# Order of the layer's steps: masks behind the feed-forward chunk, statistics and stream copy later on VectorE

### Which function is being tuned?

```python
def _layer(x, wqkv, qs, ksc, wo, lg, lb, w1, b1, w2, b2):
    h = shift_token(x)
    q, k, v = jnp.split(h @ wqkv, 3, axis=-1)
    ...
    q = l2norm(q) * qs
    k = l2norm(k) * ksc
    q, k = rotary_xpos(q, k)
    o = local_attention(q, k, v)        # windows of 64, masked, softmax
    x = x + o @ wo
    h = shift_token(x)
    h = (h - mu) / jnp.sqrt(var + 1e-05) * lg + lb
    a, g = jnp.split(h @ w1 + b1, 2, axis=-1)
    return x + (a * jax.nn.gelu(g)) @ w2 + b2
```

### Which lines change?

In each step "ff_stats" (t = 1; statistics on VectorE) moves from in front of "vals" to behind "vals" and "heads". "masks" moves from right behind "heads" to right in front of "scores", that is behind "up", "down" and "base". In steps with t = 3 "rotsum" (an addition on VectorE) moves in front of "stream" (transposes on TensorE, then a copy on VectorE and one on ScalarE). Nothing is added or removed.

```diff
@@ layer_steps, the loop over the tile steps
-                if t == 1:
-                    yield from of(BLOCKS, ("ff_stats", k))
-                yield from of(NTILES, ("vals", i), ("heads", i + 1), ("masks", i + 1))
+                yield from of(NTILES, ("vals", i), ("heads", i + 1))
                 yield from behind_heads.get(i, ())
                 if t == 0:
                     yield from of(BLOCKS, ("shift", k))
+                if t == 1:
+                    yield from of(BLOCKS, ("ff_stats", k))
                 if t == 2:
                     yield from of(BLOCKS, ("hnT", k))
                 if t == 3:
+                    yield from of(NTILES, ("rotsum", i + 2))
                     yield from of(BLOCKS, ("stream", k + 3))
                 yield from fronts.get(i, ())
                 yield from l1(*{28: ("pre",), 29: ("split", "load"), 30: ("wv",)}.get(i, ()))
-                yield from of(NTILES, ("rotsum", i + 2))
+                if t != 3:
+                    yield from of(NTILES, ("rotsum", i + 2))
                 if t == 1:
                     yield from of(BLOCKS, ("ff_rstd", k))
                 yield from of(NTILES, ("norm", i + 3))
@@
                     yield from of(BLOCKS, ("down", k - 1))
                 if t == 3:
                     yield from of(BLOCKS, ("base", k))
-                yield from of(NTILES, ("scores", i + 1))
+                yield from of(NTILES, ("masks", i + 1), ("scores", i + 1))
                 if i < NTILES - 1:
                     yield from of(BLOCKS * HC, ("to_exp", up))
```

### What did one profiled run look like?

How to read it: one execution, slowest core, us unless ns; L and a number is a source line. 1 busy time by engine, 2 the same in 40 slices (tenths; PEclk the granted TensorE clock), 3 DMA queues, 4 the chain that set the end, 5 groups by cost and what they waited for, 6 DMA issues and landing times.

```text
span 661.2 us, 14695 instructions
## 1 busy us (share of the span) xinstructions
PE 584.9 (88%) x5526; PEld 344.6 (52%) x5526; DVE 513.7 (78%) x919; ACT 369.7 (56%) x586; POOL 301.5 (46%) x254
## 2 busy tenths in 40 slices
PE   3667887899999999999999878887999999998994
PEld 2335655666766766667667547542324324454442
DVE  5886987988789788888888854888877786575783
ACT  0235353476566566674775673423575677635782
POOL 4455463655454545555663841432020011261786
PEclk9779998999999999999999999996799999999998
DMA  8303010010010101010010117070967336215441
GB/s 257 100 17 121 18 26 17 18 23 20 19 33 9 35 17 26 18 25 18 18 26 18 34 44 164 1 147 26 221 187 195 98 98 224 65 37 112 56 65 11
DMA packets 33298, 44.04 MB, mean 67 GB/s; under 512 B 9248, under 2 KB 24652, under 8 KB 32460
## 3 DMA queue, kind: packets, MB, share of 16 engines
q1 hardware_dynamic: 29260, 40.99, 23.8%
q0 software_dynamic: 3968, 2.12, 2.4%
HBM read 27.54 MB, written 8.41 MB: 54 GB/s over the span
## 4 chain that ended last, share of the span: by engine, by line
PE 51%; DVE 25%; issue 11%; POOL 5%; ACT 5%; DMA 2%; POOLq 0%; DVEq 0%; ACTq 0%
PE ps L1634 5%; PE ps L1601 5%; PE ps L1747 5%; PE ps L1610 3%; DVE ssum L1059 3%; DVE smx L1089 3%; PE ps L1833 3%; PE ps L1728 3%; POOL rnorm L659 2%; PE ps L1554 2%; DVE mneg L1291 2%; PE ps L1487 2%; PE ps L1854 2%; DVE region_b L1067 2%; PE ps L1502 2%
## 5 line engine op out<-in xcount | busy, mean ns | idle before, releaser
L659 POOL TENSOR_TENSOR rnorm<-ssum_c,neg_half 128x16 f32<-128x16 f32 x32 | 94.8, 2962 | 101.6 <-DVE ssum_c L1062 100.2
L667 POOL TENSOR_TENSOR region_r<-region_b,region_w 128x512 f32<-128x512 f32 x60 | 77.9, 1319 | 44.6 <-DVE region_b L1067 44.1
L1291 DVE TENSOR_REDUCE mneg<-ps 128x2 f32<-128x1024 f32 x64 | 77.1, 1219 | 16.1 <-PE ps L1728 16.0
L895 ACT ACTIVATE region_r<-ps 128x1024 f32<-128x1024 f32 x64 | 64.6, 1027 | 31.5 <-PE ps L1747 31.4
L788 ACT ACTIVATE region_w<-ps 128x1024 f32<-128x1024 f32 x32 | 32.8, 1026 | 55.9 <-PE ps L1488 55.9
L1487 PE MATMUL ps<-region_w,hT 128*128 128x512 f32 x64 | 37.8, 675 | 15.4 <-DVE region_b L1067 14.5
L764 ACT ACT_TABLE_LOAD x39 | 50.0, 1283 | 1.4 <-PEq L1980 0.7
L624 POOL TENSOR_TENSOR var_eps<-mv,eps 128x4 f32<-128x4 f32 x20 | 4.5, 223 | 96.0 <-DVE mv L1004 96.0
L751 POOL DMA_INDIRECT out<-region_r x24 | 38.4, 1600 | 21.5 <-DMA out<-xr 12.9
L1601 PE MATMUL ps<-region_w 128*114 128x512 f32 x96 | 45.6, 598 | 0.6 <-ACT region_w L805 0.6
L1067 DVE TENSOR_TENSOR region_b<-ps,rnorm 128x1024 f32<-128x1024 f32 x32 | 39.1, 1222 | 8.4 <-POOL rnorm L659 7.4
(11 more groups left out here) (287 smaller groups left out, 1421.2 us busy)
## 6 DMA issues: line engine op xcount, KB each, us to landing
region_w<-in_wx SPq DMA_DIRECT2D x16, 768.0 KB, 4.8
region_b<-region_w SPq DMA_DIRECT2D x56, 130.0 KB, 2.3
parts_dram<-region_b SPq DMA_DIRECT2D x6, 384.0 KB, 2.6
xs_dram<-region_w SPq DMA_DIRECT2D x1, 1548.0 KB, 7.1
region_w<-in_wqkv SPq DMA_DIRECT2D x2, 768.0 KB, 9.1
pts<-xs_dram SPq DMA_DIRECT2D x24, 64.0 KB, 2.0
region_w<-parts_dram SPq DMA_DIRECT2D x3, 384.0 KB, 6.7
region_b<-parts_dram SPq DMA_DIRECT2D x3, 384.0 KB, 7.5
```

The lines of the kernel that those rows point to most:

```text
L659: g.tensor_tensor(rnorm[:, :], ssum_c[n % 2][:, :], neg_half[:, :], ALU.pow).then_inc(S["rnormed"], 1)
L667: g.tensor_tensor(dst, src, tab, ALU.mult).then_inc(S["rot_bb"], 1)
L895: act_(dst, bank(l1_bank[what, b, i], of=2), ACT.Exp).then_inc(T["ex"], 1)
L1291: d.tensor_reduce(mneg[b % 2][:, 2 * i:2 * i + 2], bank(l1_bank[what, b, i], of=2) .rearrange("p (q t) -> p q t", q=2), AX.X, ALU.max, neg ...
```

### What were the times without the change?

| what | value |
|---|---|
| time, median of 3 | 662.52 us |
| the profiled execution's own time | 663.0 us |
| its span in the trace | 661.2 us |
| TensorE (PE) busy | 584.9 us, 88% |
| VectorE (DVE) busy | 513.7 us, 78% |
| ScalarE (ACT) busy | 369.7 us, 56% |
| GpSimd (POOL) busy | 301.5 us, 46% |
| PE busy from 200 to 300 us (tile steps) | 97.22 us of 100 |
| DVE busy from 200 to 300 us | 85.25 us of 100 |
| granted TensorE clock from 200 to 300 us | 1.00 |

### What happened to the run time?

Run time went down by 0.7%.

The changed kernel takes 658.66 us (median of 9 runs, 656.3 to 660.24) against 662.52 us of before (9 runs, 661.16 to 666.25): ratio 0.993, 95% interval 0.991 to 0.9951.

What follows compares the result with a forecast made beforehand. TensorE, busy 97.22 of 100 us in the tile steps, was taken as the bound, with only its idle time to win: 5 - 1.5 + 2 = 5.5 us, 4 us reaching the end, hence 658.5 us, range 654.5 to 662.5.

Steps and rivals of the forecast that it cites:

- Part of the idle time stands in front of the masks; 5 us won, 1.5 us given back.: Tile steps, 100 to 430 us: masks wait 6.5 us for VectorE; 5 us won over 8 blocks, 1.5 us given back.
- With t = 1 nothing fills the gap, and the 0.4 us won turns into a wait of 0.6 us.: Behind heads in t = 1: "up" waits about 0.6 us for ScalarE's copy, using up the 0.4 us won.
- VectorE stands idle 1.09 us for the stream's transposes; the norm ends about 1 us sooner; I count 2 us.: Steps with t = 3: sum put ahead of the stream's copy, norm about 1 us sooner, 2 us won on the projection's wait.
- VectorE's own chain ends late there too: At the projection's wait for the norm: only 2 of 3.4 us counted, since VectorE's chain also ends late.
- The statistics come to nothing.: Steps with t = 1: statistics (0.87 us) moved back, attention output read out earlier but norm later, no net gain.
- The strongest way to the other side: Most steps: "up" waits 0.6 us for ScalarE, maxima 0.1 to 0.2 us later over 32 steps, 665.5 us; slower 0.13.

### Why was the prediction right, and its attribution wrong?

The time was right: 658.5 us were predicted, in a range of 654.5 to 662.5, and 658.66 us were measured. The shares that the parts were given were not right, and two errors made up for each other, which is luck: the masks were to give 3.5 us and gave 1.0, the sum moved ahead of the copy on VectorE (the swap) was to give 2 us and gave 3.8.

(A step runs from one maximum of the scores on VectorE to the next; t is its number modulo 4. Steps 8 to 27 ran at a granted clock of 1.00 in every trace.)

**The main cause** is the rotation's sum moved in front of the stream copy on VectorE in steps with t = 3. With that swap alone the kernel took 655.96 us, ratio 0.9914 (0.9885 to 0.9943), 3.76 us fewer in steps 8 to 27, each step with t = 3 and a stream 11.12 instead of 12.08 us, and t = 0, 1 and 2 untouched. A step with t = 3 that has no stream (step 27) takes 11.12 us in the kernel before too. With the masks moved alone it took 660.91 us, ratio 0.9986 (0.9964 to 1.0007), and with the statistics alone 663.64 us, ratio 1.002.

**"Part of the idle time stands in front of the masks; 5 us won, 1.5 us given back."** This step failed. That a wait of TensorE ended on VectorE 17 times, for 6.5 us, was read off rightly, and the change did remove it. But a wait that goes away only pays if nothing behind it was waiting for something else. Behind the heads "up" and "down" wait for ScalarE's copies, and that wait grew from 0.6 to 6.9 us for "up" alone, with 2.0 us for "down". It grew also where the prediction had the gap filled: to 0.34 us with t = 2 and 0.29 us with t = 3. With the masks moved alone t = 0 got 0.52 us shorter and t = 1 and t = 2 together 0.35 us longer; upon the swap, t = 0 gets only 0.30 us shorter and nothing is left. The only place where the argument held is step 28, where the masks had waited 1.2 us for VectorE: 13.45 us became 12.08 us. Of the 3.5 us predicted, 1.0 us came upon the swap: 36.05 instead of 37.23 us in steps 28 to 30, less 0.19 us in steps 8 to 27 (224.31 against 224.12).

**"With t = 1 nothing fills the gap, and the 0.4 us won turns into a wait of 0.6 us."** The wait came, at 0.78 us, but it isn't what costs: with the masks left behind the heads in t = 1 and 2 the wait was 0.36 us and the step stayed at 10.97 us. In t = 2, where no "up" stands between, the masks in front of the scores cost 0.17 us, and leaving them behind the heads gave it back (11.81 to 11.64 us). That kernel took 654.81 us, against 657.33 us of the change on the same chip; steps 8 to 27 give 0.84 us of that, and the intervals of the two overlap.

**"VectorE stands idle 1.09 us for the stream's transposes; the norm ends about 1 us sooner; I count 2 us."** The mechanism was right, the size too small. The way it was to pay was the projection's wait for the norm; that wait fell by 1.4 us, from 3.4 to 2.0, while the maximum at the end of the step came earlier by 0.96 us each time. The norm starts 1.47 us sooner, not 1, because the idle time was only part of it: the sum behind the copy met an addition of GpSimd. These are the two additions of GpSimd in such a step of the kernel before:

```profile
319.73 1.27 POOL L675 TENSOR_TENSOR region_r<-y,b 128x512 f32<-128x512 f32 x1
321.08 2.13 POOL L679 TENSOR_TENSOR region_r<-region_r,xr 128x512 f32<-128x512 f32 x1
```

and these the same two after:

```profile
316.69 1.28 POOL L677 TENSOR_TENSOR region_r<-y,b 128x512 f32<-128x512 f32 x1
318.04 1.28 POOL L681 TENSOR_TENSOR region_r<-region_r,xr 128x512 f32<-128x512 f32 x1
```

Before, VectorE's sum ran from 320.57 for 1.51 us, into the first addition, and the second addition then took 2.13 us instead of 1.28. After, the sum is over (315.62 + 1.22 = 316.84) about when GpSimd begins, and all take their own time. The Trainium skill, "SBUF — State Buffer", section "Who interferes with whom", says that a VectorE instruction with two SBUF inputs contends with a GpSimd instruction that reads SBUF, that the ports they share are an exclusive lock, and that the order of issue decides who is blocked. The durations agree with it: the sum, which began second, took 0.29 us longer than its 1.22 us, and the second addition, which began during the sum, 0.85 us longer than its 1.28 us. Of the 1.47 us the next maximum gets 0.96 us; then ScalarE's gelu bounds the step (0.42 us of idle time in front of the gated product). The discount for "VectorE's own chain ends late there too" was unfounded: from that maximum on both engines kept the whole gain.

**"The statistics come to nothing."** Right: with the statistics alone the step with t = 1 went from 10.79 to 10.80 us. One irregular step of that trace, 28, took 1.70 us more, because the matmuls of "up" ran in it at a granted clock of 0.50 (3.44 instead of 1.88 us); the instructions ahead of them started when they had before. Why the clock fell there is not known.

**The strongest way to the other side**, masks bare in front of the scores and every maximum 0.1 to 0.2 us later, is what happened in t = 2 (0.17 us); it was right in kind and outweighed.

What adds up: 3.76 us from the swap and 1.0 us from the masks are the 4.8 us by which steps 8 to 30 got shorter. With the steps ahead of them that differ at the same clock (1.05 us more in step 3, 0.43 us less in step 4, 1.20 us less in step 7) it is 5.4 us. The measured 3.9 us, and 5.3 us when the change ran again, can be set against that.

By the same count the swap alone is worth 3.9 us, at the lower end of what its interval allows (3.8 to 7.6 us), and not the 6.45 us that its median shows. Its trace is 8.1 us shorter than that of before. 1.7 us of this is step 5, where the kernel before had a granted clock of 0.88 and the swap alone 1.00. 2.5 us lie behind the last maximum (252.73 against 255.25 us), and 1.8 us of these arise in one stretch of the second layer: from 610 to 614 us the kernel before had a granted clock of 0.57, and the same matmuls with the swap alone (603.5 to 607.5 us) 1.00. Where the clock falls is not tied to the swap: with the statistics alone that stretch ran at 1.00 too, and with the whole change it fell. What sets it in one execution and not in another stays open.

### What carries over to other kernels?

A wait at the head of an in-order queue is worth what it costs only after the next wait behind it has been looked up: here 6.5 us of waiting for VectorE turned into 8.9 us of waiting for ScalarE. Where an engine is idle in front of one instruction and has another one ready, put the ready one first, and check whether its present place makes it collide with GpSimd: the stretched duration of both shows it. Don't read the gain from the shares of the chain: here they moved with the masks (67% TensorE with the masks alone), and the gain came with the swap (53%). Before an irregular step is put down to an edit, look at its granted clock: 1.70 us in step 28 and 1.70 us in step 5 were that. Look for a step of the same kernel that lacks the suspected item (step 27 here): it gives the size of the gain before anything is built.

### What had not been expected of the hardware

A two-input addition of VectorE, 1.22 us by itself, took 1.51 and 2.03 us when it began 0.84 and 0.31 us after an addition of GpSimd, and ended at the same moment both times (10.25 and 10.24 us after the last maximum). An earlier start gave nothing.

Two executions of one program differ by 2 us in the opening. In the first trace of the change, four normalisations of VectorE, ahead of everything that was changed, took 3.06 us:

```profile
6.64 1.11 DVE L1013 TENSOR_SCALAR y<-xr,mv,rstd 128x128 f32<-128x128 f32 x4 [0.43 <-POOL rstd L628]
7.97 3.06 DVE L1013 TENSOR_SCALAR y<-xr,mv,rstd 128x128 f32<-128x128 f32 x4 [0.21 <-POOL rstd L628]
```

GpSimd's rows beside them differ too. Three of them from that trace:

```profile
8.30 0.29 POOL L646 TENSOR_SCALAR_AFFINE_SELECT down_one<-down_one 128x128 f32<-128x128 f32 x1
8.79 0.31 POOL L651 MEMSET region_w<- 128x256 f32 x1
10.93 0.13 POOL L656 MEMSET region_w<- 128x4 f32 x1
```

and two from the trace in which the four normalisations took 1.12 us:

```profile
8.27 0.42 POOL L646 TENSOR_SCALAR_AFFINE_SELECT down_one<-down_one 128x128 f32<-128x128 f32 x1
8.89 0.41 POOL L651 MEMSET region_w<- 128x256 f32 x1
```

In the first trace GpSimd prepares its constants undisturbed, ending at 11.06 us, and VectorE ends at 11.03 us. In the other, VectorE is done in 1.12 us, and two operations of GpSimd take 0.1 us longer. It is the same in all eight traces: VectorE took 3.06 us in three (the change, the masks alone, the statistics alone), each time ending within 0.04 us of GpSimd's last operation, and 1.11 or 1.12 us in the other five, with 0.41 or 0.42 us for GpSimd's two. That points to the two engines holding each other up, now the one and now the other. No run was made to test it, and what decides which of them waits isn't seen.

In the first trace of the change the granted clock also fell early, behind the last step: it is 0.89 in the mean from 415 to 430 us, against 1.00 in that stretch both before and when the change ran again. (With the masks left behind the heads in t = 1 and 2 it is 0.90.) TensorE had just stood idle 0.96 us for VectorE, as it had before too. Two matmuls of one projection, of before and after:

```profile
423.43 1.02 PE L1713 MATMUL ps<-region_r,region_w 128*128 128x512 f32 x2
```

```profile
418.68 1.91 PE L1715 MATMUL ps<-region_r,region_w 128*128 128x512 f32 x2
```

1.91 against 1.02 us is the lower of its two levels, 1.2 GHz, against 2.4 GHz, and the next maximum on VectorE in the second layer, behind them, started 1.2 us later than the lead of the steps would have had it.
